# Router of a hybrid block: one-hot tiles in bf16, values in three bf16 parts, and work shared with ScalarE and GpSimd

**Profile.** One profiled execution on the slowest core, in us unless ns is written; L12 is line 12 of the kernel. 1 busy time (PEld: TensorE's weight loads), 2 busy tenths in 40 slices (PEclk: granted clock), 3 DMA queues, 4 the chain that ended last, 5 costly groups with the idle time before them and its releaser, 6 DMA issues. The chain is left out here.

```text
span 8092.9 us, 160088 instructions
## 1 busy us (share of the span) xinstructions
PE 6982.8 (86%) x56680; PEld 3882.0 (48%) x56680; DVE 4681.5 (58%) x7514; ACT 3792.0 (47%) x5940; POOL 2981.4 (37%) x2952
## 2 busy tenths in 40 slices
PE   6777599999999999978369978899999999771899
PEld 3444255555555555545256645333333333340766
DVE  4666466666666666656441146677777777555211
ACT  3444355555555555545401134466666666533011
POOL 0000477777777777721003400122222222220143
PEclk9999799999999999989759999899999999885699
DMA  8666623322432232235201146433333333350111
GB/s 106 140 142 144 102 43 56 46 43 43 57 45 43 43 59 43 31 97 173 72 23 51 56 128 206 136 87 81 85 86 83 85 84 86 89 171 27 36 56 44
DMA packets 1263315, 653.12 MB, mean 81 GB/s; under 512 B 665302, under 2 KB 1244380, under 8 KB 1261404
## 3 DMA queue, kind: packets, MB, share of 16 engines
q1 hardware_dynamic: 1244508, 597.32, 33.3%
q0 software_dynamic: 18432, 50.36, 2.0%
HBM read 360.37 MB, written 285.54 MB: 80 GB/s over the span
## 5 line engine op out<-in xcount | busy, mean ns | idle before, releaser
L304 DVE TENSOR_TENSOR acc<-acc,state 128x1024 f32<-128x1024 f32 x1024 | 1262.6, 1233 | 501.5 <-PE acc L222 501.5
L319 ACT ACTIVATE state<-acc 128x1024 f32<-128x1024 f32 x1024 | 1048.8, 1024 | 1013.0 <-PE acc L250 1000.8
L1854 DVE TENSOR_REDUCE atmx<-atqp 128x2 f32<-128x1024 f32 x1024 | 1252.6, 1224 | 403.7 <-PE atqp L1773 350.0
L1908 ACT ACTIVATE atal<-atkp 128x512 f32<-128x512 f32 x2048 | 1114.1, 599 | 681.0 <-PE atkp L1782 679.7
L250 PE MATMUL acc<-dm,kr 64*128 64x256 f32 x8192 | 1129.4, 391 | 0.3 <-DVE dm L306 0.2
L193 POOL TENSOR_SCALAR kz<-kbuf,negq 128x512 f32<-128x512 f32 x256 | 655.9, 2562 | 642.5 <-PE acc L250 619.3
L250 PEld LDWEIGHTS acc<-dm,kr 64*128 64x128 f32 x8192 | 786.0, 187 | 68.9 <-issue 1.6
L199 POOL TENSOR_SCALAR kr<-krow,rowaq 128x512 f32<-128x512 f32 x512 | 792.4, 1589 | 0.0
L1752 POOL TENSOR_SCALAR_AFFINE_SELECT atlow<-atal 128x512 f32<-128x512 f32 x512 | 326.2, 637 | 1210.9 <-ACT atal L1908 1210.9
L1782 PE MATMUL atkp<-atqk 99*128 99x512 bf16 x2048 | 692.5, 387 | 53.6 <-DMA atqk<-atrow 3.9
L306 DVE TENSOR_TENSOR dm<-ret,colm 128x256 f32<-128x256 f32 x1024 | 435.3, 425 | 412.6 <-PE ret L232 412.6
(11 more groups left out here) (333 smaller groups left out, 10236.9 us busy)
## 6 DMA issues: line engine op xcount, KB each, us to landing
qk_dram<-prparts SPq DMA_DIRECT2D x384, 128.0 KB
atqk<-qk_dram SPq DMA_DIRECT2D x256, 192.0 KB, 3.0
atqk<-qk_dram SPq DMA_DIRECT2D x256, 128.0 KB, 2.8
v_rows_dram<-parts SPq DMA_DIRECT2D x32, 768.0 KB, 4.2
b_rows_dram<-parts SPq DMA_DIRECT2D x32, 768.0 KB, 6.7
rows<-v_rows_dram SPq DMA_DIRECT2D x64, 384.0 KB
rows<-b_rows_dram SPq DMA_DIRECT2D x128, 192.0 KB
xt<-in_L_attn_a_x_dram SPq DMA_DIRECT2D x32, 512.0 KB, 7.2
```

The lines of the kernel that those rows point to most:

```text
L304: nc.vector.tensor_tensor(acc[:, u], acc[:, u], state[:, par, u], ALU.mult).then_inc(scaled_ready[u], 1)
L319: nc.scalar.activation(state[:, 1 - par, u], acc[:, u], ACT.Tanh).then_inc(state_ready[u], 1)
L1854: nc.vector.tensor_reduce(mx[:, e, 0, 2 * c:2 * c + 2], qp[:, c % 2], AX_X, ALU.max, negate=True).then_inc(mx_done, 1)
L1908: nc.scalar.activation(al[:, s, h], kp[:, w % 2], ACT.Exp).then_inc(ex_done, 1)
```

**Starting point.**

| | us |
|---|---|
| median of 3 runs | 8092.14 |
| lowest, highest | 8088.13, 8095.13 |
| profiled execution, its own time | 8094.66 |
| its span in the profile | 8092.9 |
| busy: TensorE products | 6982.8 |
| busy: VectorE | 4681.5 |
| busy: ScalarE | 3792.0 |
| busy: GpSimd | 2981.4 |

**Task.**

```python
def coor_descent(s, k, n_iters, eps):
    logk = jnp.log(jnp.asarray(k, dtype=s.dtype))
    def step(ab, _):
        a, b = ab
        sb = (s + b) / eps
        a = eps * (logk - jax.scipy.special.logsumexp(sb, axis=-1, keepdims=True))
        b = -jax.nn.relu(s + a)
        return ((a, b), None)
    (a, b), _ = jax.lax.scan(step, (jnp.zeros_like(s[..., :1]), -s), None, length=n_iters)   # 50
    return jnp.exp((s + a + b) / eps)

light_out = feed_forward(x, light_gamma, light_w1, light_b1, light_w2, light_b2)
s = jnp.einsum('bnd,d->bn', x, routing_token)
scores = coor_descent(s, effective_k, N_ITERS, EPS)
sel_scores, sel_idx = jax.lax.top_k(scores, NUM_HEAVY)                 # 256 of 512
sel_scores = sel_scores + jax.lax.stop_gradient(1.0 - sel_scores)
routed = jnp.take_along_axis(x, sel_idx[..., None], axis=1)
routed_out = feed_forward(routed, heavy_gamma, heavy_w1, heavy_b1, heavy_w2, heavy_b2)
routed_out = routed_out * sel_scores[..., None]
heavy_out = jnp.zeros_like(x).at[batch_idx, sel_idx].set(routed_out)
return light_out + heavy_out
```

**Change tried.** The one-hots become bf16. Index and gate are split by VectorE into three bf16 parts each, which together carry the f32 value; TensorE multiplies with the six columns, and a reduction over the three parts takes the place of the copy out of PSUM. VectorE makes three of the four one-hots of a batch row; the fourth is made by ScalarE in two operations, Relu(1 - |place - slot|). The loops take four batch rows in an iteration where they took two. In the loop for the scores, the bias of the exp (`nm`) is computed by GpSimd where VectorE did it ahead of `sb_`.

```diff
--- before.py
+++ after.py
@@ -1112,20 +1112,26 @@
         slot_no = sb("slot_no", [P, SLOTS])
         maskT = sb("maskT", [P, 4, NB])
         vals = sb("vals", [P, 4, NB, 2])
+        left = sb("left", [P, 2, 4, NB, 2])
+        vparts = sb("vparts", [P, 4, NB, 2, 3], BF16)
         pm = sb("pm", [P, 4, NB])
         slot = sb("slot", [P, 4, NB])
-        hot = sb("hot", [P, 2, 4, SLOTS])
+        away = sb("away", [P, 2, SLOTS])
+        hot = sb("hot", [P, 2, 4, SLOTS], BF16)
+        nslot = sb("nslot", [P, NB])
+        listed = sb("listed", [P, 2 * NB])
         idx = sb("idx", [P, 2 * NB], I32)
         gates = sb("gates", [P, 2 * NB])
         pt = ps("pt", [P, 2, 4 * NB])
         pp = ps("pp", [P, 4, NB])
-        pl = ps("pl", [P, NB, 2, 2])
+        pl = ps("pl", [P, NB, 2, 2, 3])
         loaded, id0, id_ready, c_ready, made = map(sem, ("ld", "id0", "id1", "c", "made"))
         max_done, sb_done, nm_done, ex_done, ln_done, na_done, z_done, score_done = map(
             sem, ("max", "sb", "nm", "ex", "ln", "na", "z", "sc"))
         work_done, top_done, mask_done, comp_done, gate_done, turned, mT, vT, pos_done, pm_done, slot_done = map(
             sem, ("work", "top", "mask", "comp", "gate", "turn", "mT", "vT", "pos", "pm", "slot"))
-        hot_done, list_done, idx_done, stored = map(sem, ("hot", "list", "idx", "st"))
+        hot_done, away_done, last_hot, slot_neg, split, summed, list_done, idx_done, stored, passed = map(
+            sem, ("hot", "away", "lhot", "neg", "split", "sum", "list", "idx", "st", "pass"))
         block = ctx.enter_context(nc.Block())
 
         @block.sync
@@ -1149,6 +1155,11 @@
             for t in range(4):
                 nc.gpsimd.iota(vals[:, t, :, 0], pattern=[[T, NB]], base=t * P, channel_multiplier=1,
                                allow_small_or_imprecise_dtypes=True).then_inc(c_ready, 1)
+            pool.wait_ge(max_done, 1)
+            with pool.Fori(0, ITERS - 1) as k:
+                pool.wait_ge(na_done, k + 1)
+                pool.sem_inc(passed, 1)
+                nc.gpsimd.tensor_scalar(nm[:], smax[:], na[:], -1.0, ALU.min, ALU.mult).then_inc(nm_done, 1)
 
         @block.tensor
         def _(pe):
@@ -1166,16 +1177,18 @@
                 for t2 in range(t + 1):
                     mm = nc.tensor.matmul(pp[:, t], (upto if t2 == t else ones)[:], maskT[:, t2], start=(t2 == 0), stop=(t2 == t))
             mm.then_inc(pos_done, 1)
-            pe.wait_ge(vT, 1)
+            pe.wait_ge(split, 5)
             pe.sem_inc(list_done, 2)
-            with pe.Fori(0, NB // 2) as m:
-                for e in (0, 1):
-                    b = m * 2 + e
-                    pe.wait_ge(hot_done, b * 4 + 4)
+            with pe.Fori(0, NB // 4) as m:
+                for k in range(4):
+                    b, e = m * 4 + k, k % 2
+                    pe.wait_ge(hot_done, b * 3 + 3)
+                    pe.wait_ge(last_hot, b + 1)
+                    pe.sem_inc(passed, 1)
                     for h in range(2):
                         for t in range(4):
-                            mm = nc.tensor.matmul(pl[:, bass.ds(b, 1), h, :], hot[:, e, t, h * P:h * P + P],
-                                                  vals[:, t, bass.ds(b, 1), :], start=(t == 0), stop=(t == 3))
+                            mm = nc.tensor.matmul(pl[:, bass.ds(b, 1), h].rearrange("p o x s -> p (o x s)"), hot[:, e, t, h * P:h * P + P],
+                                                  vparts[:, t, bass.ds(b, 1)].rearrange("p o x s -> p (o x s)"), start=(t == 0), stop=(t == 3))
                     mm.then_inc(list_done, 1)
 
         @block.vector
@@ -1188,7 +1201,6 @@
             with dve.Fori(0, ITERS - 1) as k:
 
                 dve.wait_ge(na_done, k + 1)
-                nc.vector.tensor_scalar(nm[:], smax[:], na[:], -1.0, ALU.min, ALU.mult).then_inc(nm_done, 1)
                 nc.vector.tensor_scalar(sb_[:], s[:], na[:], None, ALU.min).then_inc(sb_done, 1)
                 dve.wait_ge(ln_done, k + 1)
                 nc.vector.tensor_scalar(na[:], lg[:], math.log(KEEP), nm[:], ALU.subtract, ALU.subtract).then_inc(na_done, 1)
@@ -1218,16 +1230,29 @@
             dve.wait_ge(pm_done, 1)
             nc.vector.tensor_scalar(slot[:], pm[:], -1.0, None, ALU.add).then_inc(slot_done, 1)
             dve.wait_ge(slot_done, 1)
-            with dve.Fori(0, NB // 2) as m:
-                for e in (0, 1):
-                    b = m * 2 + e
-
+            nc.vector.tensor_scalar(nslot[:], slot[:, 3], -1.0, None, ALU.mult).then_inc(slot_neg, 1)
+            dve.wait_ge(vT, 1)
+            nc.vector.tensor_copy(vparts[:, :, :, :, 0], vals[:]).then_inc(split, 1)
+            dve.wait_ge(split, 1)
+            nc.vector.tensor_tensor(left[:, 0], vals[:], vparts[:, :, :, :, 0], ALU.subtract).then_inc(split, 1)
+            dve.wait_ge(split, 2)
+            nc.vector.tensor_copy(vparts[:, :, :, :, 1], left[:, 0]).then_inc(split, 1)
+            dve.wait_ge(split, 3)
+            nc.vector.tensor_tensor(left[:, 1], left[:, 0], vparts[:, :, :, :, 1], ALU.subtract).then_inc(split, 1)
+            dve.wait_ge(split, 4)
+            nc.vector.tensor_copy(vparts[:, :, :, :, 2], left[:, 1]).then_inc(split, 1)
+            with dve.Fori(0, NB // 4) as m:
+                for k in range(4):
+                    b, e = m * 4 + k, k % 2
                     dve.wait_ge(list_done, b + 1)
-                    for t in range(4):
+                    dve.sem_inc(passed, 1)
+                    for t in range(3):
                         nc.vector.tensor_scalar(hot[:, e, t], slot_no[:], slot[:, t, bass.ds(b, 1)], None, ALU.is_equal).then_inc(hot_done, 1)
             dve.wait_ge(list_done, NB + 2)
-            nc.vector.tensor_copy(idx[:], pl[:, :, :, 0].rearrange("p b h -> p (b h)")).then_inc(idx_done, 1)
-            nc.vector.tensor_copy(gates[:], pl[:, :, :, 1].rearrange("p b h -> p (b h)")).then_inc(idx_done, 1)
+            nc.vector.tensor_reduce(listed[:], pl[:, :, :, 0].rearrange("p b h s -> p (b h) s"), AX_X, ALU.add).then_inc(summed, 1)
+            dve.wait_ge(summed, 1)
+            nc.vector.tensor_copy(idx[:], listed[:]).then_inc(idx_done, 1)
+            nc.vector.tensor_reduce(gates[:], pl[:, :, :, 1].rearrange("p b h s -> p (b h) s"), AX_X, ALU.add).then_inc(idx_done, 1)
 
         @block.scalar
         def _(act):
@@ -1241,6 +1266,18 @@
                 nc.scalar.activation(lg[:], tot[:], ACT.Ln).then_inc(ln_done, 1)
             act.wait_ge(z_done, 1)
             nc.scalar.activation(score[:], z[:], ACT.Exp).then_inc(score_done, 1)
+
+            act.wait_ge(slot_neg, 1)
+            act.wait_ge(c_ready, 6)
+            with act.Fori(0, NB // 4) as m:
+                for k in range(4):
+                    b, e = m * 4 + k, k % 2
+                    act.wait_ge(list_done, b + 1)
+                    act.sem_inc(passed, 1)
+                    nc.scalar.activation(away[:, e], slot_no[:], ACT.Abs, bias=nslot[:, bass.ds(b, 1)]).then_inc(away_done, 1)
+                    act.wait_ge(away_done, b + 1)
+                    act.sem_inc(passed, 1)
+                    nc.scalar.activation(hot[:, e, 3], away[:, e], ACT.Relu, bias=1.0, scale=-1.0).then_inc(last_hot, 1)
 
 
 def heavy_phase(nc, tag, xr_rows, x2, lidx, lgate, gamma, w1, b1, w2, b2):
```

**Effect.** Run time went down by 1.7%.

| | before | after |
|---|---|---|
| median, us | 8093.64 (4 runs) | 7958.6 (4 runs) |
| lowest, highest, us | 8088.13, 8100.09 | 7952.85, 7965.14 |
| ratio after / before | | 0.9833, 95% interval 0.9816 to 0.985 |
| span in the profile, us | 8092.9 | 7951.1 |

The medians are 135 us apart, 1.7%. The changed kernel lies inside the forecast range, 11 us above the forecast.

A forecast was written before the change was run, and what follows sets the result against it. The prediction took TensorE to bound the list stage of the two router phases, which run alone between barriers. Saving 66 us there and 6 us in the exp loop, twice, gives 144 us: 7948 us, range 7928 to 7984 us.

The forecast's parts named there:

- TensorE's weight passes: List stage: 512 f32 passes of 213 ns become 256 bf16 passes; products 0.86 us a row, at most 1.7, from 3.41 us.
- The list loop: List stage of each router: about 1.25 us a batch row with the hand-over, 40 us for 32 rows, from 109 us.
- the tightest engine: List stage: ScalarE becomes tightest, with Abs, a wait for itself and Relu at about 1.1 us a row.
- The two routers' list stages: Each router's list stage saves 109 - 40 - 2.7 = 66 us.
- the splits of the values and the sum over the parts: List stage: five dependent splits, the negation and the longer sum add about 2.7 us.
- the sharing: List stage: VectorE makes three one-hots a row in 0.86 us, from four in 1.14 us; ScalarE makes the fourth.
- nm on GpSimd: Exp loop: GpSimd finishes nm within sb_'s 0.47 us, removing a 0.13 us delay of sb_; 49 iterations save 6 us.
- The slow hand-over to GpSimd: Exp loop: slow hand-overs to GpSimd would take back the 6 us saved; no separate chance given.
- The sum: Both routers: 66 us from the list stage and 6 us from the exp loop each, twice 72 us is 144 us.
- The forecast's chances: Whole kernel: faster 0.97, same 0.02, slower 0.01.
- The clock: Phase behind the routers: the clock is already at its lower level, so that phase has none to lose.

**Why the prediction was right, with steps that missed.**

**The main cause: TensorE's weight passes.** The forecast put the gain on TensorE's passes in the list stage. With the bf16 tiles alone the kernel took 7957.7 us, as with the whole change (7958.6 us, from 8093.6 us); with all the rest of the change, but f32 tiles, it took 8095.2 us, the ratio to before being 1.0004 (0.9994 to 1.0013). So bf16 is the whole of the 135 us. 512 f32 passes of 213 ns became 256 bf16 passes, and the eight products of a batch row fell from 3.41 to 0.77 us at the same clock of 0.50. The forecast estimated 0.86 us, a quarter of f32's time; measured is a little less, 96 ns a product against 426. Weight loads and products changed together, so the runs don't say how the gain divides between the two. The Trainium skill's page "FP8 and Floating Point Precision", TensorE Precision Notes, lists "True FP32: 4 passes through PE array"; the trace agrees in size, with a factor of 4.4 a product, though its records show two weight loads for each f32 product, which start 213 ns apart, and one for each bf16 product.

**The list loop: 1.25 us a row forecast, 1.19 us measured.** The forecast called ScalarE the tightest engine, at about 1.1 us for its two dependent operations, and added the hand-overs. The size was about right: the two take 1.05 us. But ScalarE is not a limit by itself: it was busy for 22.55 us of 30, and where a buffer was free it started its rows 0.95 us apart. The limit is the round trip through two buffers, whose parts are 1.05 us on ScalarE, 0.32 us until TensorE starts, about 0.77 us of products and 0.20 us until ScalarE starts on the freed buffer: 2.34 us for two rows, 1.17 us a row. With four buffers in place of two a row took 1.11 us. TensorE set the pace then: the one-hots were ready 2.4 us ahead of it, and its rows started 1.01 us apart within a turn of the loop and 1.41 us apart across it. So that 1.25 us came close was in part luck. The two routers' list stages gave 70.8 us each, less 2.75 us for the splits of the values and the sum over the parts: 68 us each, where 66 us was forecast.

**What the sharing was worth: nothing.** The forecast gave a quarter of the one-hots to ScalarE, and had four on VectorE at 1.14 us, without asking what a row would cost that way. It is 1.20 us, and with all four on VectorE the stage's passes span 37.6 us against 38.2 us with ScalarE's help. VectorE saves the 0.3 us of a one-hot, but TensorE then waits for ScalarE's two dependent operations and a longer hand-over: from the start of a row's one-hots to its first product it is 1.37 us, and 1.32 us with VectorE alone.

**The wrong step: nm on GpSimd.** The forecast let GpSimd finish nm, the bias of the exp, within the 0.47 us of `sb_`, the VectorE operation beside it, and saved 6 us in each exp loop, 12 us in all. Measured, the 49 iterations became no shorter: 2.09 us each against 2.08 us, 0.7 us more for a loop. The mechanism forecast for the gain was there: `sb_` starts 0.13 us earlier. But nm takes 514 ns on GpSimd beside `sb_` (it took 200 ns on VectorE), ends last, and the exp starts 0.15 us later behind `sb_` than it did. The slow hand-over to GpSimd that the forecast feared was not it: nm starts 0.04 us after `sb_` (3958.53 against 3958.49 us). The cause is the company, not the operation: with nm held back until `sb_` was done it took 277 ns. In the changed kernel nm ends at 3959.04 us, 0.07 us after `sb_` (3958.97 us), as if it could not finish while VectorE's operation ran. The Trainium skill's "GPSIMD Engine Reference", 1. Specifications, says that GpSimd's SBUF interfaces are shared with VectorE, with contention where VectorE runs in a mode that uses two ports or reads two inputs from SBUF; the 277 against 514 ns would fit that if `sb_` ran in such a mode. Which mode it ran in no run here shows, nor what a form of `sb_` that leaves the interface to GpSimd would give, so the mechanism behind the 514 ns stays open.

**The sum.** Twice 68 us, less 0.7 us for each exp loop, is 135 us, which is the difference of the medians. The forecast said 2 x (66 + 6) = 144 us: the 9 us missing are the 12 us of the exp loops and the 1.4 us that they lost, of which 4 us came back from list stages that were 2 us better than forecast. The forecast's chances did not go with its own time: where faster means by 2% or more, 7948 us is 1.8% below before and counts as the same, as the measured 1.7% does, yet faster had 0.97.

**The clock.** The forecast counted no loss of clock behind the routers, since TensorE ran at 0.50, the 1.2 GHz level, though busy for 30 of 30 us in a window of the list stage. It runs at 0.50 after the change as well. In the 20 us from 3.5 us after the heavy phase's first gather the granted clock was 0.60 before the change and 0.59 after it, and 1.00 in the next 20 us in both, so nothing was lost there.

**What to carry to other kernels.**

Where TensorE is busy all the time with products of few columns, count its weight passes: an f32 one-hot as weights cost more than four times a bf16 one here, and an exact f32 value can still be carried as three bf16 columns beside it for a few short splits. Before a second engine is given part of the work behind the bottleneck, work out the round with the bottleneck gone and one engine alone: here the one engine was as fast. And before an engine is named as the next limit, add up the round trip through the buffers and divide it by their number: here no engine was busy all the time. An operation moved to GpSimd to run beside VectorE should be priced with VectorE running, since the small one here took 514 ns beside it and 277 ns by itself.

**What the runs showed of the hardware.**

A 32x1 operation of GpSimd took 277 ns when VectorE was idle and 514 ns when it was started beside a 32x512 operation of VectorE, which itself hardly changed (476 ns beside it, 474 ns without it). And TensorE did not go straight from one row's eight products to the next, even with the next row's one-hots ready 2.4 us ahead: by the profile 0.24 us passed between them within a turn of its loop and 0.65 us across it, so that rows of 0.77 us started 1.01 and 1.41 us apart.
